# Second expert product of a mixture-of-experts block as three float32r products

## The diff under test

Relu writes a rounded float32r tile (`hidT_h`), and VectorE makes the rest (`hidT_l`) from PSUM and that tile. W2 is rounded in the same way into `w2h` and a rest `w2l` by ScalarE and VectorE, one expert in each group of the first routing. The second product becomes high times high, high times rest and rest times high: twelve float32r matmuls per tile in place of four float32 ones. The rests of W2 lie in the buffers of the attention's K stacks, so they are stored to HBM (4 MB) when the first expert loop begins and loaded back when the attention's scores are done. Two thirds of the K stacks' ones are written after the first expert loop in place of the start. W1's ring moves to the buffer of the attention's exponentials.

```diff
--- before.py
+++ after.py
@@ -60,6 +60,7 @@
     xs_dram = nc.dram_tensor("xs_lists", [SPARE + P, DX], F32, kind="Internal").ap()
     x1_dram = nc.dram_tensor("x_after_ffn0", [N + ASIDE * P, D], F32, kind="Internal").ap()
     x1_tok = x1_dram.rearrange("(t p) d -> p t d", p=P)
+    w2l_dram = nc.dram_tensor("w2_low_parts", [P, E, FC, D], F32, kind="Internal").ap()
     qk_dram = nc.dram_tensor("qk_parts", [2, 2, 4, P, S], F32, kind="Internal").ap()
 
     with ExitStack() as ctx:
@@ -71,8 +72,11 @@
 
 
         x = sb("x", [P, 3 * TPB, D])
-        scratch = sb("scratch", [P, TPB * (D + DX) + 4 * S])
-        w2s = sb("w2s", [P, E, FC, D])
+        scratch = sb("scratch", [P, TPB * (D + DX)])
+        part2 = sb("part2", [P, 4, S], F32R)
+        w2h = sb("w2h", [P, E, FC, D], F32R)
+        hidT_h = sb("hidT_h", [P, 2, F], F32R)
+        hidT_l = sb("hidT_l", [P, 2, F], F32R)
 
 
 
@@ -100,20 +104,20 @@
 
         part = parts[:, 0:4 * S].rearrange("p (n s) -> p n s", n=4)
         flat = parts[:].bitcast(F32)
-        w1_ring = scratch[:, 0:4 * DC * F].rearrange("p (r c f) -> p r c f", r=4, c=DC)
+        w2_raw = scratch[:, 0:2 * FC * D].rearrange("p (r c d) -> p r c d", r=2, c=FC)
+        w2l = kst[:, 0:2].rearrange("p u g s -> p (u g s)").rearrange("p (e c d) -> p e c d", e=E, c=FC)
         xn_n = scratch[:, 0:TPB * D].rearrange("p (i d) -> p i d", d=D)
         xn_r = scratch[:, TPB * D:TPB * (D + DX)].rearrange("p (i d) -> p i d", d=DX)
-        part2 = scratch[:, TPB * (D + DX):TPB * (D + DX) + 4 * S].rearrange("p (n s) -> p n s", n=4).bitcast(F32R)
         xn_p = flat[:, 0:TPB * DX].rearrange("p (i d) -> p i d", d=DX)
         pad_rows = probs[:, PSLOTS - 1, 0:DX]
         probs_flat = probs[:].rearrange("p r s -> p (r s)")
+        w1_ring = probs_flat[:, 0:4 * DC * F].rearrange("p (r c f) -> p r c f", r=4, c=DC)
         part_first = [probs_flat[:, n * 4 * S:(n + 1) * 4 * S].rearrange("p (n s) -> p n s", n=4).bitcast(F32R)
                       for n in range(2)]
         xn0 = [probs_flat[:, n * TPB * DX:(n + 1) * TPB * DX].rearrange("p (i d) -> p i d", d=DX) for n in range(4)]
 
         osb_flat = osb[:].rearrange("p n s -> p (n s)")
         xs = flat[:, 0:4 * DX].rearrange("p (r d) -> p r d", r=4)
-        hidT = flat[:, 4 * DX:4 * DX + 2 * F].rearrange("p (r d) -> p r d", r=2)
         attn_flat = attn[:].rearrange("p a q n -> p (a q n)")
         le = attn_flat[:, 0:TILES * E].rearrange("p (j e) -> p j e", e=E)
         lep = osb_flat[:, 0:TILES * E].rearrange("p (j e) -> p j e", e=E)
@@ -178,7 +182,11 @@
 
         s_x = [sem(f"x_loaded{n}") for n in range(3)]
         s_x1_put = [sem(f"x_copied_to_sum{n}") for n in range(3)]
-        s_w = sem("ffn_weights_loaded")
+        s_w = [sem(f"w2_loaded_{w}") for w in ("even", "odd")]
+        s_w2h = sem("w2_high_made")
+        s_w2l = sem("w2_low_made")
+        s_w2put = sem("w2_low_stored")
+        s_w2back = sem("w2_low_reloaded")
         s_wg = sem("gate_weights_loaded")
         s_small = sem("small_weights_loaded")
         s_sorted = sem("qkv_columns_sorted")
@@ -234,6 +242,7 @@
                 self.w1 = [sem(f"{n}_w1_loaded{r}") for r in range(4)]
                 self.h = sem(n + "_hidden_made")
                 self.relu = sem(n + "_hidden_relu")
+                self.low = sem(n + "_hidden_low_made")
                 self.y = sem(n + "_y_made")
                 self.idx = sem(n + "_row_tokens")
                 self.sel = sem(n + "_row_weight_picked")
@@ -569,7 +578,9 @@
 
             def pe(eng):
                 eng.wait_ge(r.tabs, 1)
-                eng.wait_ge(s_w, 16 * E)
+                eng.wait_ge(s_w2l, E)
+                if q is x1:
+                    eng.wait_ge(s_w2back, 16)
 
                 def weights_of(tile):
                     return eng.value_load(exp_tab[0:1, ds(tile, 1)], min_val=0, max_val=E - 1)
@@ -585,7 +596,7 @@
                     if live(i, 1):
                         w = (u + 1) % 2
                         ge(eng, q.xT, i)
-                        ge(eng, q.relu, i - 2)
+                        ge(eng, q.low, i - 2)
                         eng.wait_ge(q.w1[(u + 3) % 4], turns(i, u, 1))
                         for j in range(FC):
                             for c in range(DC):
@@ -597,17 +608,21 @@
                     if live(i, 2):
                         e = weights_of(i - 2)
                         w = u % 2
-                        ge(eng, q.relu, i - 1)
+                        ge(eng, q.low, i - 1)
                         ge(eng, q.ysb, i - 3)
                         for c in range(FC):
-                            mm = nc.tensor.matmul(ps[:, 6 + w, 0:D], hidT[:, w, c * P:(c + 1) * P],
-                                                  w2s[:, ds(e, 1), c:c + 1, :].rearrange("p a b f -> p (a b f)"),
-                                                  start=(c == 0), stop=(c == FC - 1))
+                            for n, (hT, w2x) in enumerate(((hidT_h, w2h), (hidT_h, w2l), (hidT_l, w2h))):
+                                mm = nc.tensor.matmul(ps[:, 6 + w, 0:D], hT[:, w, c * P:(c + 1) * P],
+                                                      w2x[:, ds(e, 1), c:c + 1, :].rearrange("p a b f -> p (a b f)"),
+                                                      start=(c == 0 and n == 0), stop=(c == FC - 1 and n == 2))
                         mm.then_inc(q.y, 1)
                 steps(eng, body)
 
             def act(eng):
                 pads(eng, r, range(E // 2, E))
+                if q is x0:
+                    eng.wait_ge(s_w2l, E)
+                    eng.dma_start(w2l_dram[:], w2l.bitcast(F32)).then_inc(s_w2put, 16)
 
                 def body(i, u):
                     if live(i, 0):
@@ -618,11 +633,18 @@
                         w = (u + 1) % 2
                         ge(eng, q.h, i)
                         ge(eng, q.y, i - 2)
-                        nc.scalar.activation(hidT[:, w, :], ps[:, 2 + w, :], ACT.Relu).then_inc(q.relu, 1)
+                        nc.scalar.activation(hidT_h[:, w, :], ps[:, 2 + w, :], ACT.Relu).then_inc(q.relu, 1)
                 steps(eng, body)
 
             def dve(eng):
                 def body(i, u):
+                    if live(i, 1):
+                        w = (u + 1) % 2
+                        ge(eng, q.relu, i)
+                        ge(eng, q.y, i - 2)
+                        nc.vector.scalar_tensor_tensor(hidT_l[:, w, :], ps[:, 2 + w, :], 0.0,
+                                                       hidT_h[:, w, :].bitcast(F32), ALU.max, ALU.subtract
+                                                       ).then_inc(q.low, 1)
                     if live(i, 2):
                         w, v = u % 2, (u + 2) % 4
                         ge(eng, q.y, i - 1)
@@ -1308,6 +1330,29 @@
                 eng.wait_ge(r0.lg, g)
             dve_norm_copy(eng, r0.norm, g)
 
+        w2_rows = w2.rearrange("e (c p) f -> p e c f", p=P)
+
+        def act_w2_load(eng, e):
+            if e >= 2:
+                eng.wait_ge(s_w2l, e - 1)
+            eng.dma_start(w2_raw[:, e % 2], w2_rows[:, e]).then_inc(s_w[e % 2], 16)
+
+        def act_k_ones(eng, first, last):
+            for par in range(2):
+                row = 64 * par + 3 * DH
+                nc.scalar.copy(
+                    kst[:, first:last].rearrange("p u (g r) s -> p r (u g) s", r=2)[:, par],
+                    ident[:, row:row + 1].unsqueeze(2).broadcast_to([P, (last - first) * PAIRS, S])).then_inc(s_kones, 1)
+
+        def act_w2_high(eng, e):
+            eng.wait_ge(s_w[e % 2], 16 * (e // 2 + 1))
+            nc.scalar.copy(w2h[:, e], w2_raw[:, e % 2]).then_inc(s_w2h, 1)
+
+        def dve_w2_low(eng, e):
+            eng.wait_ge(s_w2h, e + 1)
+            nc.vector.tensor_tensor(w2l[:, e], w2_raw[:, e % 2], w2h[:, e].bitcast(F32), ALU.subtract
+                                    ).then_inc(s_w2l, 1)
+
         def dve_route0(eng, g):
             ahead = g + 2 if g + 2 < B else None
             if ahead is not None:
@@ -1322,6 +1367,7 @@
             if ahead is not None:
                 dve_rows(eng, r0.norm, ahead, xnb(ahead),
                          (lambda: all_sent(eng, r0, ahead - 4)) if ahead >= 4 else None)
+            dve_w2_low(eng, g)
             if ahead is not None:
                 dve_route0_copy(eng, ahead)
 
@@ -1339,6 +1385,9 @@
             act_route(eng, r0, g)
             if g == 0:
                 act_route0_copy(eng, 1)
+            elif g + 1 < E:
+                act_w2_load(eng, g + 1)
+            act_w2_high(eng, g)
             if g + 2 < B:
                 act_route0_copy(eng, g + 2)
 
@@ -1356,8 +1405,6 @@
 
         @block.sync
         def _(eng):
-            w2_rows = w2.rearrange("e (c p) f -> p e c f", p=P)
-
             def rows_in(g):
                 if g >= 3:
                     eng.wait_ge(r0.norm.xn, TPB * (g - 2))
@@ -1375,7 +1422,6 @@
             for g in range(B):
                 if g >= 3:
```

(16 more changed lines are left out.)

## The computation

```python
def _L0_ffn_ref(x, Wg, W1, W2):          # x: 4096 tokens x 256 after a layernorm
    logits = xt @ Wg                       # 8 experts
    topw, topi = jax.lax.top_k(softmax(logits), 2)
    combine = one_hot(topi) weighted by topw / sum(topw)
    h = relu(einsum('nd,edf->enf', xt, W1))    # W1: 8 x 256 x 512
    y = einsum('enf,efd->end', h, W2)          # W2: 8 x 512 x 256
    return einsum('ne,end->nd', combine, y)
x = x + 0.5 * ffn(layernorm(x))
x = x + attention(layernorm(x))            # 16 heads of 16, 8 sequences of 512
x = x + 0.5 * ffn(layernorm(x))
```

## Baseline

| what | number |
| --- | --- |
| time before, median of 3 | 1363.63 us |
| profiled execution: time, span | 1362.19 us, 1360.4 us |
| TensorE, VectorE, ScalarE busy | 1203.4, 664.3, 524.5 us |
| 290 to 330 us (first expert loop): TensorE busy, granted clock | 40.00 of 40.00 us, 1.00 |
| same stretch: DMA share, bytes per time | 0.87, 207 GB/s |
| 1220 to 1260 us (second expert loop): DMA share, bytes per time | 0.81, 205 GB/s |
| 1060 to 1330 us: VectorE's L635 waited for the adds' DMA | 75.3 us in 27 waits |

### One profiled run, no edit

The page is one execution under the profiler, slowest core; times in us unless marked ns, Lnnn a source line. Parts: engine busy times, 40 slices in busy tenths (PEclk is TensorE's granted clock), DMA queues, the critical chain, the costliest instruction groups (busy, mean ns, idle before and its releaser), DMA issues.

```text
span 1360.4 us, 25046 instructions
## 1 busy us (share of the span) xinstructions
PE 1203.4 (88%) x6900; PEld 887.1 (65%) x6901; DVE 664.3 (49%) x2076; ACT 524.5 (39%) x1005; POOL 410.2 (30%) x328
## 2 busy tenths in 40 slices
PE   5543999999958999999999999999986399999997
PEld 4543999999955445555554555455443399999997
DVE  6662222222224876877777777767742422222221
ACT  4001222222212275666666565656663022222221
POOL 3776444444431000020303030110211334444444
PEclk9999999999988699999999999999988599999999
DMA  9636888888746825453435454554001579888885
GB/s 300 219 106 207 211 213 208 216 209 211 212 96 124 157 48 110 79 136 71 122 67 128 74 110 95 91 129 64 33 23 41 152 215 214 211 210 209 211 210 111
DMA packets 139880, 199.03 MB, mean 146 GB/s; under 512 B 18464, under 2 KB 77856, under 8 KB 139552
## 3 DMA queue, kind: packets, MB, share of 16 engines
q1 hardware_dynamic: 110320, 159.61, 45.1%
q0 software_dynamic: 27456, 36.46, 14.2%
q10 hardware_dynamic: 2032, 2.12, 0.9%
HBM read 136.13 MB, written 63.87 MB: 147 GB/s over the span
## 4 chain that ended last, share of the span: by engine, by line
PE 72%; DVE 9%; ACT 6%; issue 6%; POOL 4%; DMA 1%; ACTq 1%; SPq 0%; POOLq 0%; DVEq 0%
PE ps L592 19%; PE ps L603 18%; PE ps L866 7%; PE ps L830 7%; PE ps L886 6%; PE ps L731 4%; POOL xs_lists L454 4%; DVE mx L855 4%; PE ps L582 2%; ACT probs L873 2%; PE ps L932 2%; PE ps L738 2%; PE ps L357 2%; ACT scratch L717 1%; DVE stats L291 1%
## 5 line engine op out<-in xcount | busy, mean ns | idle before, releaser
L855 DVE TENSOR_REDUCE mx<-ps 128x1 f32<-128x512 f32 x512 | 332.9, 683 | 131.6 <-PE ps L830 130.0
L873 ACT ACTIVATE probs<-ps 128x512 f32<-128x512 f32 x512 | 293.5, 602 | 210.6 <-PE ps L866 203.3
L592 PE MATMUL ps<-xT,scratch 128*128 128x128 f32 x2304 | 283.7, 277 | 0.0
L603 PE MATMUL ps<-w2s,parts 128*128 x1152 | 272.2, 379 | 0.0
L592 PEld LDWEIGHTS ps<-xT,scratch 128*128 128x128 f32 x2304 | 271.8, 194 | 0.1
L635 DVE TENSOR_SCALAR attn<-ps,wrow 128x256 f32<-128x256 f32 x144 | 69.6, 484 | 408.8 <-PE ps L603 268.9
L830 PE MATMUL ps<-kst,qst 128*128 128x512 f32 x512 | 254.6, 506 | 9.9 <-DVE mx L855 6.4
L866 PE MATMUL ps<-qst,kst 128*128 128x512 f32 x512 | 216.9, 426 | 9.3 <-ACT probs L873 6.4
L603 PEld LDWEIGHTS ps<-w2s,parts 128*128 128x128 f32 x1152 | 208.0, 190 | 22.4
L621 ACT ACTIVATE parts<-ps 128x512 f32<-128x512 f32 x144 | 86.0, 597 | 209.1 <-PE ps L592 209.1
L325 POOL TENSOR_TENSOR rstd<-veps,mhalf 128x4 f32<-128x4 f32 x24 | 24.8, 1032 | 460.1 <-DVE veps L300 460.0
(11 more groups left out here) (147 smaller groups left out, 895.7 us busy)
## 6 DMA issues: line engine op xcount, KB each, us to landing
scratch<-in_L_ffn_W SPq DMA_DIRECT2D x144, 512.0 KB, 4.0
parts<-xs_lists SPq DMA_DIRECT2D x144, 130.0 KB, 2.4
qst<-qk_parts SPq DMA_DIRECT2D x96, 128.0 KB, 4.5
kst<-qk_parts SPq DMA_DIRECT2D x90, 128.0 KB, 5.9
qk_parts<-parts SPq DMA_DIRECT2D x28, 256.0 KB
qk_parts<-scratch SPq DMA_DIRECT2D x28, 256.0 KB
x<-in_L_attn_X SPq DMA_DIRECT2D x8, 512.0 KB, 5.4
w2s<-in_L_ffn_W SPq DMA_DIRECT2D x8, 512.0 KB, 6.9
```

The lines of the kernel that those rows point to most:

```text
L592: mm = nc.tensor.matmul(ps[:, 2 + w, j * P:(j + 1) * P], w1_ring[:, (u + 3) % 4, c, j * P:(j + 1) * P], xsT[:, w, c * P:(c + 1) * P], star ...
L603: mm = nc.tensor.matmul(ps[:, 6 + w, 0:D], hidT[:, w, c * P:(c + 1) * P], w2s[:, ds(e, 1), c:c + 1, :].rearrange("p a b f -> p (a b f)"), ...
L855: nc.vector.tensor_reduce(mx[:, U % 2, col:col + 1], ps[:, max_bank(U, s), :], AXX, ALU.max).then_inc(s_red, 1)
L873: nc.scalar.activation(probs[:, (32 * U + s) % PSLOTS, :], ps[:, 4 + s % 2, :], ACT.Exp, scale=LOGIT_SCALE).then_inc(s_exp, 1)
```

## Measured

Run time went down by 1.7%.

The kernel takes 1340.75 us in place of 1362.57 us (medians of four runs each, 1337.46 to 1343.88 and 1360.52 to 1364.37 us): a ratio of 0.983, 95% interval 0.9815 to 0.9853, 21.8 us faster. The profiled executions have spans of 1360.4 and 1337.9 us, 22.5 us apart, and this difference can be laid out stage by stage.

A forecast was written before the change was run, and what follows sets the result against it. TensorE would need 3.4 us per tile in the expert loops, with adds and loads slowing it to 3.5 us. The terms 33 - 8 - 2 + 4 gave 27 us saved: 1337 us, range 1314 to 1358 us.

The forecast's parts named there:

- The product's price: Second product in the two expert loops: twelve float32r matmuls, 1.4 us instead of about 1.75 us, 48 us over 144 tiles.
- Adds and loads behind TensorE: Expert loops: adds and loads slow one another, so 3.5 us per tile against TensorE's 3.4 us; 33 us gain counted.
- VectorE's waits for adds: Second expert loop before the change: VectorE already waits for scatter adds in 27 tiles, so adds follow TensorE closely.
- the store of 4 MB: Beside the first tiles' loads: 20 us of traffic at 207 GB/s, of which 8 us counted as delay.
- the splits of W2: Splitting W2 beside a GpSimd-bound routing, counted as 2 us of cost.
- the shorter start: At the start, two thirds of the 10.52 us of ones leave the chain; 4 us back counted.
- The reload: Loading W2's rests back in a stretch with idle queues, late ones in the wait for the sums; expected hidden.
- The rival: Expert loops: adds and W1 loads already set 3.7 us; no tile gain, store and splits cost 12 us: 1376 us; slower 0.11.

## Looking back

### Why the prediction was right

It forecast 1337 us, 27 us faster, by a faster second product; measured were 1340.75 us, 21.8 us faster. The way was right, and so was the mechanism of the gain; three of the smaller terms were mis-sized, in part against each other. **The main cause is TensorE's second product, which takes 1.43 us per tile in place of 1.73 us;** with the float32 product alone put back the kernel took 1372.03 us, 0.65% above the kernel before.

- **The product's price.** It was to take 1.4 us, by twelve float32r matmuls of 0.12 us. It takes 1.43 us. TensorE's time in the two loops fell by 20.0 and 20.2 us, 40 in all (144 x 0.30 us is 43; the ramps at both ends gain less).
- **Adds and loads behind TensorE.** GpSimd adds each finished tile to the sum in HBM, beside the loads of rows and W1. The forecast slowed the tile from TensorE's 3.4 us to 3.5 us for this, so it counted 33 of 48 us. In the loop nothing was lost: a tile takes 3.43 us and TensorE has no gaps. The price came at the ends instead: the last add is issued 7.6 and 6.1 us after TensorE's last product, against 2.2 and 2.1 us before, 9.4 us in all. The net, 31 us, is near the 33 us forecast, but the payment was another, so this agreement is in part luck: four buffers of finished tiles absorb the adds' delay until the loop ends, and then the backlog must be drained. With half of W1's bytes left out the tails were 2.5 and 2.4 us and the kernel took 1329.19 us. And the limit is as near as was thought: with two of the three products left out the time fell only to 1335.14 us, and from the first transposes of a loop to its last add the two loops took 263.4 and 255.5 us against 261.8 and 260.0 us with all three. The forecast had read VectorE's waits for adds as the sign that adds were close. In the changed kernel these waits fell, from 53.6 to 20.2 us between 130 and 370 us of the first loop, although the tails grew; VectorE now waits for relu before that, which can hide them. The tail is the safer sign.
- **The store, the splits and the start.** Forecast were 8 us for the store of 4 MB, 2 us for the splits of W2 and 4 us back from the shorter start, 6 us in sum; the first tile starts 7.8 us later (127.28 in place of 119.53 us). All three terms were mis-sized. The gift at the start is 1.1 us: the first scatter of the routing comes at 22.4 us in place of 23.5 us, since the chain that ran through the ones (10.52 us on ScalarE before) now runs through the load and the statistics of the first rows. The store costs 5.3 us, behind the last scatter: its rows land after 7.83 us in place of 2.43 us, and with the store issued later they landed after 2.46 us. The routing between the first and the last scatter takes 3.6 us longer (94.0 us in place of 90.4 us), against 2 us forecast. Its trace shows where: seven scatters on GpSimd that start beside VectorE's subtraction that makes a rest of W2 (1.2 us) take up to 2.12 us in place of 0.96 us, some 6 us more in all, while GpSimd waits 2.6 us less between the groups. No run took the splits out alone.
- **The reload.** It was to be hidden, and from the last add of the first loop to the first tile of the second the time is 683.6 us against 683.0 us.
- **The rival.** The strongest way to a slower kernel was that adds and loads already set the pace, with nothing gained per tile and 12 us of cost, 1376 us. With the float32 product put back the kernel took 1372 us, so the cost side was near, 9 us of the 12; the premise was wrong, since a tile takes 3.43 us and not 3.7 us.

The Trainium skill, page FP8 and Floating Point Precision, section TensorE Precision Notes, counts a true float32 product as four passes (high and low parts of both sides). By it three products would be three quarters of 1.73 us, 1.30 us as an estimate, if each float32r product were one such pass. The trace has 1.43 us, and the measurement decides; why a float32r product of 256 columns takes 0.12 us and not a quarter of the 0.43 us of the float32 product, which is 0.108 us, no run here tells.

### What to carry to other kernels

A float32 product replaced by three float32r products saved 17% of that product's time (1.73 to 1.43 us), not a quarter, and the split's own work and traffic must be paid before any of it is kept: here 9 of 31 us. Before making a busy engine faster, read how far the next stage trails it at the end of the loop; a delay that fits under the buffers does not show in the loop and is paid as a longer drain at its end (2.2 to 7.6 us here). The next step in this kernel is the adds and the bytes beside them: a second product of a third of the matmuls brought only 5.6 us, half of W1's bytes 11.6 us.

### What the runs showed of the hardware

Timeline of the kernel after, weight loads of the second product in the steady loop (start us, us):

```profile
251.11 0.19 PEld L615 LDWEIGHTS ps<-kst,hidT_h 128*128 128x128 f32 x1
251.23 0.19 PEld L615 LDWEIGHTS ps<-w2h,hidT_l 128*128 128x128 f32 x1
251.35 0.19 PEld L615 LDWEIGHTS ps<-w2h,hidT_h 128*128 128x128 f32 x1
```

A weight load of 128 columns with a float32r matmul of 256 columns goes every 0.12 us, at a granted clock of 1.00. A float32 matmul of the same columns stands in the trace as two records of 0.216 us (1.73 us for eight), so one float32r matmul costs 0.55 of such a record and not half. The records of W1's float32 products of 128 columns, also with one load each, go at 1.79 / 16 = 0.11 us.

The DMA share is no measure of bytes: with W1's bytes halved it fell from 0.88 to 0.77 while the rate fell from 220 to 156 GB/s. What stays are the adds and the rows of the lists, in rows of about 1 KB; that they keep the engines busy is the likely reason, and was not measured by itself.

In the routing a scatter on GpSimd can stand still beside a VectorE subtraction of two SBUF tiles (timeline of the kernel after):

```profile
47.74 1.04 POOL L463 DMA_INDIRECT xs_lists<-probs,slot  x1 [0.20 <-issue]
...
49.09 2.12 POOL L463 DMA_INDIRECT xs_lists<-probs,slot  x1 [0.30 <-issue]
49.15 1.22 DVE L1353 TENSOR_TENSOR kst<-scratch,w2h 128x1024 fp32r<-128x1024 f32 x1
```

The subtraction ends at 50.37 us and the scatter at 51.21 us, 0.84 us later. In seven of the eight groups such a scatter ends 0.83 to 0.85 us after the subtraction, whenever it began; in the eighth the scatter began 0.10 us ahead of the subtraction and took the usual 0.96 us.
